# Two decoder layers with gated cross-attention: the softmax row and denominators placed anew, pieces reordered, loads split, fillers added

**Profile.** How to read it: one execution, slowest core, us unless ns; L and a number is a source line. 1 busy time by engine, 2 the same in 40 slices (tenths; PEclk the granted TensorE clock), 3 DMA queues, 4 the chain that set the end, 5 groups by cost and what they waited for, 6 DMA issues and landing times.

```text
span 366.1 us, 8088 instructions
## 1 busy us (share of the span) xinstructions
PE 317.7 (87%) x3254; PEld 250.0 (68%) x3254; DVE 245.1 (67%) x460; ACT 216.6 (59%) x337; POOL 123.9 (34%) x128
## 2 busy tenths in 40 slices
PE   7795899999999999999989988999988488996235
PEld 6455788887877878878877777778776435765123
DVE  6488755857659668576697482479999524335895
ACT  2633465776676656766765387778766426443553
POOL 6879324627625254262210073034560100001100
PEclk9999699999999999999999999999999969999655
DMA  4496932975947729759486542331000000000001
GB/s 136 148 244 159 180 121 86 221 171 141 216 124 184 200 81 213 157 143 208 114 197 142 174 180 93 132 132 44 3 0 0 2 0 0 2 3 1 0 2 25
DMA packets 14809, 40.08 MB, mean 109 GB/s; under 512 B 3546, under 2 KB 7770, under 8 KB 14772
## 3 DMA queue, kind: packets, MB, share of 16 engines
q1 hardware_dynamic: 13156, 35.16, 36.4%
q0 software_dynamic: 1136, 3.23, 3.9%
q10 hardware_dynamic: 480, 1.18, 1.1%
HBM read 18.13 MB, written 0.23 MB: 50 GB/s over the span
## 4 chain that ended last, share of the span: by engine, by line
PE 60%; DVE 23%; ACT 7%; issue 4%; DMA 2%; ACTq 1%; POOL 1%; SPq 0%; DVEq 0%
PE bank L457 9%; PE bank L384 9%; PE banks L436 8%; DVE rowmax L1239 7%; PE bank L371 5%; PE bank L360 4%; PE banks L749 4%; DVE recip L1207 3%; DMA ctx_nat<-ctx_in 2%; PE bank L864 2%; PE bank L466 2%; DVE h_lo L1323 2%; ACT probs L973 2%; DVE o_all L1209 1%; PE bank L706 1%
## 5 line engine op out<-in xcount | busy, mean ns | idle before, releaser
L1239 DVE TENSOR_REDUCE rowmax<-bank 128x1 f32<-128x500 f32 x168 | 108.5, 674 | 38.3 <-PE bank L457 36.9
L973 ACT ACTIVATE probs<-banks 125x896 f32<-125x896 f32 x96 | 86.4, 917 | 41.5 <-PE banks L436 22.5
L457 PE MATMUL bank<-k_hi,qd_hi 128*128 128x500 f32 x168 | 71.0, 460 | 9.9 <-DVE rowmax L1239 8.0
L436 PE MATMUL banks<-q_st,k_st 97*125 97x224 f32 x384 | 60.8, 288 | 1.2 <-ACT probs L973 1.0
L436 PEld LDWEIGHTS banks<-q_st,k_st 97*125 97x125 f32 x384 | 53.6, 193 | 8.3 <-ACT probs L973 4.0
L457 PEld LDWEIGHTS bank<-k_hi,qd_hi 128*128 128x128 f32 x168 | 30.4, 193 | 23.9 <-issue 13.3
L384 PE MATMUL bank<-probs,v_aug 125*18 125x112 f32 x1536 | 41.5, 260 | 1.1 <-ACT probs L973 1.1
L1570 POOL CAST k_hi<-k_f 128x500 fp32r<-128x500 f32 x21 | 12.6, 600 | 84.4 <-ACT k_f L902 84.4
L384 PEld LDWEIGHTS bank<-probs,v_aug 125*18 125x18 f32 x1536 | 35.4, 98 | 7.4 <-ACT probs L973 4.8
L1629 POOL TENSOR_TENSOR w_lo<-w_sb,w_hi 128x512 fp32r<-128x512 f32 x16 | 22.7, 1427 | 29.3 <-DVE w_hi L1269 28.9
L1559 POOL TENSOR_TENSOR k_lo<-k_f,k_hi 128x500 fp32r<-128x500 f32 x24 | 30.0, 1251 | 4.2 <-ACT k_f L902 1.1
(11 more groups left out here) (252 smaller groups left out, 556.7 us busy)
## 6 DMA issues: line engine op xcount, KB each, us to landing
k_st<-k_hi SPq DMA_DIRECT2D x64, 187.5 KB, 5.5
ctx_nat<-ctx_in SPq DMA_DIRECT2D x9, 750.0 KB
k_st<-k_lo SPq DMA_DIRECT2D x28, 187.5 KB, 6.5
ctx<-ctx_in SPq DMA_DIRECT2D x6, 750.0 KB
w_sb<-w_in POOLq DMA_DIRECT2D x4, 512.0 KB, 11.5
q_st<-qd_hi SPq DMA_DIRECT2D x64, 28.0 KB, 3.1
late<-late_in POOLq DMA_DIRECT2D x1, 861.5 KB, 8.9
q_st<-qd_lo SPq DMA_DIRECT2D x28, 28.0 KB, 3.3
```

The source lines that it names most:

```text
L436: last = mm(bank[2 * (t % 2) + g // 2][0:KT, GC * (g % 2):GC * (g % 2) + GC], k_st[par][0:97, g, KT * t:KT * t + KT], q_st[0:97, par, GC * ...
L457: mm(bank[SBANK + u % 2][:, 0:CH], qd_hi[:, o, 128 * c:128 * c + 128], k_hi[:, o, CH * m:CH * m + CH], start=True, stop=True).then_inc(sem ...
L973: A(probs[0:KT, (NT * b + t) % RING, :].rearrange("p (a c) -> p a c", a=2), ps_all[0:KT, 2 * (t % 2):2 * (t % 2) + 2, 0:2 * GC], ACT.Exp). ...
L1239: V.tensor_reduce(rowmax[:, NCH * c + m:NCH * c + m + 1], bank[SBANK + u % 2][:, 0:CH], AX.X, ALU.max)\
```

**Starting point.**

| what | value |
|---|---|
| time, median of 3 runs | 368.14 us (365.22 to 371.65) |
| profiled execution: time / span | 368.07 us / 366.1 us |
| TensorE (PE) busy | 317.7 us, 87% of the span |
| VectorE (DVE) busy | 245.1 us, 67% |
| ScalarE (ACT) busy | 216.6 us, 59% |
| GpSimd (POOL) busy | 123.9 us, 34% |
| mean granted TensorE clock | 0.947 of full speed |

**Reference program.**

```python
x = x + tanh(g_xattn[0]) * xattn0(layernorm(x), ctx, ctx)    # 16 heads of width 8
x = x + tanh(g_ffn[0])   * moe(layernorm(x))                 # 8 experts, top 1, exact gelu
x = x + tanh(g_xattn[1]) * xattn1(ctx, ctx, layernorm(x))    # one head of width 128
x = x + tanh(g_ffn[1])   * ffn1(layernorm(x))                # quantised, 3-tap convolution, silu

# xattn0, per batch and head
scores = (q @ k.T) / sqrt(8);  attn = softmax(scores);  out = attn @ v;  return out @ Wo + bo
```

**Modification.**

- The denominators' product of batch b-1 goes from the end of step b to the middle of it, ahead of the first value burst. VectorE normalises after 13 of the 21 rows. Rows from the thirteenth on change banks, so that bank 5 is free for the denominators.
- Row chunks go through all seven query columns for one third of the keys, and then the next third.
- The last scores of a step come ahead of the second value burst.
- The maxima are spread to one row of PSUM from a stationary operand of one column (before, 128 columns by broadcast), and the extra contraction row moves from partition 96 to partition 0.
- The pieces T, K and V follow a table of orders; step 0 has another order.
- Context loads are split in 112 and 13 rows.
- In the opening, four DMA issues go from ScalarE to GpSimd, one row chunk comes earlier, and the second part of the token transposes and queries comes later.
- Filler matmuls (`keep_warm`) are put in at four places behind the steps.

```diff
+        def pieces(b):
+            if b == 0:
+                order = ("V0", "V1", "T0", "T1", "V2", "K0", "T2", "K1", "K2")
+            else:
+                order = ("T0", "V0", "T1", "K0", "V1", "V2", "K1", "T2", "K2")
+            return [(p[0], int(p[1])) if b < NB - 2 or (p[0] == "V" and b < NB - 1) else None for p in order]
...
         def row_block(b, u):
-            return (u % RT, u // RT) if b < 0 else (u // NCH, u % NCH)
+            return u % RT, u // RT
+
+        NORM_AT = 13
+
+        def row_bank(b, u):
+            return SBANK + (u + (b >= 0 and u >= NORM_AT)) % 2
...
+            def load_ctx(dst, n, name, at=slice(0, TPC * NCH * D)):
+                for rows in (slice(0, 112), slice(112, KT)):
+                    sp.dma_start(dst[rows, at], ctx_v[n, rows, at]).then_inc(sem(name), 16)
...
                     if u == 1:
                         wait(pe, sem("row_placed_v"), b + 1)
-                        wait(pe, sem("recip_done"), b - 1)
+                    if b >= 0 and u == NORM_AT:
+                        pe.wait_ge(sem("row_done"), SROWS * (b + 1) + u)
+                    if u == NORM_AT + 1:
+                        wait(pe, sem("recip_done"), b)
...
                 for c in range(RT):
-                    ins = mm(bank[SBANK + c // 4][:, 128 * (c % 4):128 * (c % 4) + 128], negmax[:, c:c + 1].to_broadcast([128, 128]),
-                             ident_r[:, :], start=True, stop=True)
+                    ins = mm(bank[SBANK + c // 4][0:1, 128 * (c % 4):128 * (c % 4) + 128], negmax[:, c:c + 1], ident_r[:, :],
+                             start=True, stop=True)
...
                 row_chunks(b, 12, 13)
+                if b > 0:
+                    pe.wait_ge(sem("row_done"), SROWS * (b + 1) + 12)
+                    denominators(b - 1, bank[5])
                 values(b, 0, 4)
                 row_chunks(b, 13, 15)
-                Vp(b, 2)
+                piece(b, 5)
                 scores(b, 7)
...
                 row_chunks(b, 20, 21)
+                scores(b, 11)
                 values(b, 4, 8)
                 spread_maxima(b)
-                scores(b, 11)
-                K(b, 2)
-                if b > 0:
-                    pe.wait_ge(sem("row_placed_v"), b + 2)
-                    denominators(b - 1, bank[5])
+                piece(b, 8)
...
             ctx_transposes(12, 18)
+            keep_warm(8, bank[4])
             transpose_x("ln2")
+            keep_warm(2, bank[4])
...
             half_to_tokens(1)
+            keep_warm(30, bank[2])
             hidden_to_tokens(0)
...
             hidden_products(1)
+            keep_warm(24, bank[2])
             hidden_to_tokens(1)
...
-                        if j == 1:
-                            act.wait_ge(*k_part("lo", 0, NCH - 1))
-                            for g in range(QG):
-                                act.dma_start(k_st[0][64:96, g, :].bitcast(fp32), k_lo[32 * g:32 * g + 32, 0, :].bitcast(fp32))\
-                                    .then_inc(sem("k_stacked0"), 16)
...
-                row_maxima(b, 0, SROWS)
+                row_maxima(b, 0, NORM_AT)
+                if b > 0:
+                    normalise(b - 1, bank[5])
+                row_maxima(b, NORM_AT, SROWS)
                 batch_maxima(b)
                 copy_maxima(b)
-                if b > 0:
-                    normalise(b - 1, bank[5])
...
+            pool.wait_ge(*k_part("lo", 0, NCH - 1))
+            for g in range(QG):
+                pool.dma_start(k_st[0][65:97, g, :].bitcast(fp32), k_lo[32 * g:32 * g + 32, 0, :].bitcast(fp32))\
+                    .then_inc(sem("k_first_lo"), 16)
```

More of the change, by code:

```diff
@@ L188, in flamingo_kernel, with taken, bank_free @@
         SROWS = RT * NCH
+        def pieces(b):
[4 more added lines that the diff above has]
+            return [(p[0], int(p[1])) if b < NB - 2 or (p[0] == "V" and b < NB - 1) else None for p in order]
+        def taken(b, piece):
+            kind, j = piece
+            n = b + 1 if kind == "V" else b + 2
+            return sem({"T": "ctx_T_done", "K": "k_f_done", "V": "v_done"}[kind]), NCH * n + j + 1
+        def bank_free(b, i):
+            ahead = [p for p in pieces(b)[:i] if p]
+            if ahead:
+                return taken(b, ahead[-1])
+            return taken(b - 1, ("K", NCH - 1)) if b > 0 else (sem("ln0_xT"), 2)
         OPENING = [("T", 1, 0, 2), ("T", 1, 1, 3), ("T", 1, 2, 0), ("K", 1, 0, 1), ("K", 1, 1, 2), ("K", 1, 2, 3),
@@ L228, in q_count, with k_count @@
             return 16 * 12 * (b // 2 + 1) - (0 if b % 2 else 16 * 12)
+        def k_count(b):
+            return 16 * 12 * (b // 2 + 1) - (0 if b % 2 else 16 * 4)
         def act_rounds(n):
@@ L279, in body @@
                     sp.wait_ge(sem("t_done"), NCH * (b + 3))
-                    sp.dma_start(ctx_nat[0:KT, par, :], ctx_v[n, :, :]).then_inc(sem(f"ctx_loaded{par}"), 16)
+                    load_ctx(ctx_nat[:, par, :], n, f"ctx_loaded{par}")
             sp.wait_ge(sem("qd_hi_done"), 1)
@@ L289, in _ @@
                 for blk in range(2):
-                    sp.dma_start(k_st[0][32 * blk:32 * blk + 32, g, :].bitcast(fp32),
+                    sp.dma_start(k_st[0][1 + 32 * blk:33 + 32 * blk, g, :].bitcast(fp32),
                                  k_hi[32 * g:32 * g + 32, 0, :].bitcast(fp32)).then_inc(sem("k_stacked0"), 16)
@@ L293, in _ @@
                 sp.wait_ge(sem("t_done"), NCH * (n - 1))
-                sp.dma_start(ctx_nat[0:KT, n % 2, :], ctx_v[n, :, :]).then_inc(sem(f"ctx_loaded{n % 2}"), 16)
+                load_ctx(ctx_nat[:, n % 2, :], n, f"ctx_loaded{n % 2}")
             for b in range(NB):
@@ L300, in load_pair @@
                 for bb in range(2):
-                    sp.dma_start(ctx_pair[p][0:KT, bb, :], ctx_v[2 * p + bb, :, :]).then_inc(sem(f"pair_loaded{p}"), 16)
+                    load_ctx(ctx_pair[p][:, bb, :], 2 * p + bb, f"pair_loaded{p}")
             for o in range(2):
-                sp.wait_ge(sem(f"k_stacked{o}"), 16 * 12 * NB // 2)
+                sp.wait_ge(sem(f"k_stacked{o}"), k_count(NB - 2 + o))
             sp.wait_ge(sem("row_mm"), SROWS * NB)
@@ L425, in scores @@
                         pe.wait_ge(sem("q_first_lo"), 16 * 4)
+                        pe.wait_ge(sem("k_first_lo"), 16 * 4)
                         pe.wait_ge(sem("k_f_done"), 2 * NCH)
@@ L429, in scores @@
                         pe.wait_ge(sem("k_ones_high"), 2)
-                    pe.wait_ge(sem(f"k_stacked{par}"), 16 * 12 * (b // 2 + 1))
+                    pe.wait_ge(sem(f"k_stacked{par}"), k_count(b))
                     wait(pe, sem(f"q_stacked{par}"), q_count(b))
@@ L473, in opening @@
                 tokens_transposed(0)
-                pe.wait_ge(sem("ctx_first0"), 16)
+                pe.wait_ge(sem("ctx_first0"), 32)
                 transpose_ctx(0, 0, bank[0])
                 queries(0)
-                pe.wait_ge(sem("ctx_first1"), 16)
+                pe.wait_ge(sem("ctx_first1"), 32)
                 transpose_ctx(0, 1, bank[1])
@@ L480, in opening @@
                 keys_product(0, 0, bank[3])
-                pe.wait_ge(sem("ctx_loaded0"), 16)
+                pe.wait_ge(sem("ctx_loaded0"), 32)
                 transpose_ctx(0, 2, bank[2])
                 pe.wait_ge(sem("ctx_T_done"), 2)
+                row_chunks(-1, 0, 1)
                 keys_product(0, 1, bank[0])
-                row_chunks(-1, 0, 2)
+                row_chunks(-1, 1, 2)
                 pe.wait_ge(sem("ctx_T_done"), 3)
@@ L494, in opening @@
                         if j == 0:
-                            pe.wait_ge(sem("ctx_loaded1"), 16)
+                            pe.wait_ge(sem("ctx_loaded1"), 32)
                         else:
@@ L500, in opening @@
                         if j == 0:
+                            tokens_transposed(1)
                             pe.wait_ge(sem("k_f_done"), NCH)
@@ L505, in opening @@
                         if j == 0:
+                            queries(1)
                             pe.wait_ge(sem("early_b"), 16)
@@ L512, in opening, with piece @@
                 spread_maxima(-1)
-            def T(b, j):
-                if b < NB - 2:
-                    if j == 0:
[L518 to L527, removed]
-                    transpose_ctx(b + 2, j, bank[MBANK])
-            def K(b, j):
-                if b < NB - 2:
-                    if j == 1:
-                        pe.wait_ge(sem("v_done"), NCH * (b + 2))
-                    pe.wait_ge(sem("ctx_T_done"), NCH * (b + 2) + max(j, 1) + 1)
-                    keys_product(b + 2, j, bank[MBANK])
[L537 to L548, removed]
+            def piece(b, i):
+                if pieces(b)[i] is None:
+                    return
+                kind, j = pieces(b)[i]
+                pe.wait_ge(*bank_free(b, i))
+                if kind == "T":
+                    if j == 0:
+                        pe.wait_ge(sem(f"ctx_loaded{b % 2}"), 32 * (b // 2 + 2))
```

(75 more changed lines are left out.)

34 lines of the change are left out of this document (13 added, 21 removed).

**Predicted.** The prediction took TensorE to set the time in the steps. It summed about 6 us in the steps, 3 us in the opening and 3 us in the tail to 12 us saved, and predicted 356 us, 348 to 363.

**Effect.** Faster: a run takes 3.7% less time than it did.

The changed kernel takes 353.05 us (median of 4 runs, 352.41 to 354.03) against 367.71 us before (median of 4 runs, 365.22 to 371.65). The ratio is 0.9625, with a 95% interval of 0.9566 to 0.9684, so it is 3.75% faster, 14.7 us by the medians. The profiled executions have spans of 366.1 us and 350.3 us, 15.8 us apart.

A forecast was written before the change was run, and what follows sets the result against it.

The forecast's parts named there:

- The seam of the step: At each step's end: moving VectorE's reciprocal and scaling to mid-step, under the value burst, saves 0.7 us in each of six steps.
- The spread of the maxima from one column: In the steps: the spread, 0.93 us a step, loads one column in place of 128, saving 0.3 us in seven steps.
- The fillers ahead of the first pair's scores: In the tail: filler products before these scores, which take 5.2 us at a granted clock of 0.52, give back 2 us.
- The fillers of the last part: In the last feed-forward part of the tail: filler products give back 1 us.
- The DMA issues taken off ScalarE: In the opening: four issues holding ScalarE from 20.16 to 23.93 us go to GpSimd, saving 2 us.
- The contexts over more engines: In the opening: loading the contexts over more engines saves 1 us.
- The strongest way to the other side: Steps and tail: mid-step stalls cancel the seam's gain and half-clock fillers delay the last transposes, near 370 us; no separate chance.

**Why the prediction was right, and where it was not.**

The prediction said 356 us, and 353.05 us was measured: the direction and nearly the size were right. Of its six terms, two were under-sized, one was nearly twice too large, two came to nothing and one was not tried alone, and the largest single part of the gain was not in it. That the sum of 12 us came so near 14.7 us is in part luck: about 5 us that it did not have stood against 3 us of terms that gave nothing.

**The main cause of the gain is that GpSimd's fill no longer stalls a VectorE cast at the start of step 0.** The fill of one row of the key stack takes 5.09 us. In the kernel before it began just ahead of VectorE's rounding of the queries, which took 4.32 us instead of the 0.34 us that it takes alone. TensorE ran out of work for 4.9 us and then ran at the 1.2 GHz level for about 6 us. In the changed kernel, with the opening's order and the fill's place both put back, the kernel took 359.71 us; with the order alone put back, 354.35 us. The fill is thus worth 5.4 us there, over a third of the gain of 14.7 us. In the kernel before, the fill moved alone shortened the profiled span by 4.9 us, though the medians by only 2.9 us. With the fill alone put back in the changed kernel nothing was lost (352.16 us), because there the cast is issued first: the change removes the stall in two ways, and one is enough.

**The seam of the step was over-sized.** The forecast took 0.7 us in each of six steps for moving the reciprocal and the scaling (the pair) from the end of the step into its middle. With the denominators and the pair put back at the end of each step, the kernel took 355.24 us, 2.2 us more, and a step 23.89 us instead of 23.49 us: 0.4 us. The forecast charged nothing for the pair in mid-step; it still costs 0.7 us there, against 1.1 us at the seam. **The spread of the maxima from one column (forecast 0.3 us a step) was under-sized**: it gives 0.42 us by its length on the chain, and 0.5 us is what the seam leaves of a step's gain. No run puts the spread back alone. Together steps 2 to 5 gained 0.84 to 0.88 us each, for 1.0 us forecast, and step 1 gained nothing. From the close of step 0 to the last batch's reciprocal, behind all the seams, the gain is 5.3 us for the 6 us forecast.

**The fillers ahead of the first pair's scores (forecast 2 us) held and were under-sized.** Without them the kernel took 357.21 us, 4.2 us more by the medians and 2.6 us in the profiled runs.

**The fillers of the last part (forecast 1 us) gave nothing.** Without them the kernel took 352.76 us. They held TensorE's granted clock at 0.85 instead of 0.50 and shortened a group of transposes from 1.96 to 1.09 us, but VectorE's and ScalarE's chain ended at the same moment. The forecast gave no row for this term, and did not look at which chain ends last there.

**The DMA issues taken off ScalarE (forecast 2 us) gave nothing.** Back on ScalarE, the kernel took 352.49 us. The spread that closes the opening did come 1.27 us later, 0.37 us of it from an earlier delay, but in the changed kernel VectorE's cast waits for GpSimd's subtraction in any case, which took the rest back.

**The contexts over more engines (forecast 1 us) are not tried alone.** In the opening TensorE waited for the context loads before (2.5 us in two places at its weight loads, 1.5 us at its matmuls), and no longer does after. How much of the opening's 2 us belongs to them stays open. With the fill alone moved in the kernel before, step 0 closed at 53.2 us, and in the changed kernel at 50.83 us. These 2.4 us are not told apart between the loads, the shorter spread and the new orders of rows and pieces; the DMA issues and the opening's order, each put back, did not cost them.

**What the sum missed** was in the chain of waits of the kernel before, in its opening: the line of the query cast with 4.33 us for 336 columns, where the same line's cast of 112 columns had taken 0.22 us at 8.77 us. The three moved lines of the fill stood in the full diff, and the forecast did not connect the two.

The strongest way to the other side was that the pair stalls the rows in mid-step by as much as it frees at the seam, and that fillers at half clock push back the last transposes. The first is true by about two thirds (0.7 of 1.1 us). The second cost nothing: over the 8.10 us of the first 60 filler instructions the granted clock was 0.84, the transposes behind them started at 329.57 us instead of 328.73 us, but took 1.04 us instead of 1.96 us and so ended as early (330.61 and 330.69 us).

What stays open besides: why single runs of the kernel before lie between 365 and 372 us, and why the fill moved alone gave less by the medians than in its trace. Where the clock falls around the pairs' scores differs between profiled runs (the first pair, the second, or both), which is a candidate and is not shown to be all of it.

**What to carry to other kernels.**

An instruction that takes several times what its size asks for is the first thing to look at on the chain, even in a short stage: look at what GpSimd runs at the same time, and when it ends. A long fill on one partition is safe where VectorE reads only PSUM, as its new place beside the row reductions shows, and it is better to place it there than to trust that the other engine comes first. Fillers are worth placing where TensorE's next work itself is on the chain, and worth nothing where VectorE and ScalarE end later anyway.

**What the runs showed of the hardware.**

- A GpSimd fill that starts first holds up a VectorE cast from SBUF to SBUF until the fill ends. In the kernel before the cast began 0.97 us after the fill and ended 0.2 us after it. With the opening's order and the fill put back, it began 0.18 us after the fill and ended 0.18 us after it. With the fill out of the way it took 0.34 us. Behind a GpSimd subtraction that ended at 30.66 us, the cast ended at 30.85 us. The Trainium skill, "SBUF — State Buffer", section "SBUF: two separate sides", says that the two engines share a port pair as an exclusive lock: of a VectorE instruction in a two-port mode and a GpSimd instruction, the one that starts first has it for the whole instruction. The traces agree in who waited and for how long; no run here shows in which mode the cast ran.
- The same fill does not block every VectorE instruction: a subtraction with two SBUF inputs took 0.51 us during it and 0.51 us without it, and reductions from PSUM took 0.67 us each. The same section of the Trainium skill says that a VectorE instruction with two SBUF inputs contends only with a GpSimd instruction that reads SBUF. A fill has no input, and the trace agrees. The scaling of the outputs, which has two SBUF inputs, took 1.02 us beside a GpSimd subtraction and 0.39 us without one.
- The waiting shows in the trace as a long instruction, not as idle time: VectorE is listed as busy for 3.86 us of the 4 us from 34 to 38 us in the kernel before.
- After TensorE stood idle from 34 to 38 us, its granted clock was 0.50 and 0.54 in the next two stretches of 3 us, while it was busy for 2.81 and 3.00 us of them.
- The spread's seven products with a stationary operand of one column took 0.51 us on the chain, against 0.93 us with 128 columns; a single weight load lasted 82 ns, against 190 ns.
